# Neighbourhood attention on eight cores: the score matmuls of four heads in one burst, read by VectorE in one burst

## Chip, cores, metric

One Trainium2 chip, eight cores, one program. Two images are split over the cores: cores 0 to 3 work on image 0, cores 4 to 7 on image 1. The metric is the device time of the slowest core in microseconds (us), lower is better.

## What is computed

Input x is (2, 128, 64, 64) float32. After a group norm, layer 0 is a neighbourhood attention with a residual MLP, layer 1 a causal linear attention with a mixture of experts. The change lies in the neighbourhood attention alone:

```python
# 4 heads of 32 channels, a window of 7 x 7 keys around each of 64 x 64 queries
q = qkv[0] * DH ** -0.5
attn = einsum('bnhwd,bnhwijd->bnhwij', q, Kw) + rpb[:, bih, biw]
attn = softmax(attn.reshape(..., 49))
out = einsum('bnhwij,bnhwijd->bnhwd', attn, Vw)
```

## The kernel before, in words

The attention stage covers 64 rows of an image in eight **bands** m of 8 rows. A band has 8 **steps** s, so there are 64 steps, called g = 8m + s. A step is one head (g % 4) for one half of the band's width. Steps 4n to 4n+3 are the four heads of one half, called a **quad** n here. Each step holds 32 queries in each of four strips (128 partitions), in two halves t of 140 keys each. The order on each engine is written out by hand in a loop over g; engines meet by semaphores.

What a step needs, in the order of the data:

- PE `scores`: Q times KEY. Each matmul is a 32 x 32 tile of the array (row group = head, column group = strip), 140 columns, float32. The four heads have one bank each, SP[0] to SP[3]. A call makes two heads (16 matmuls) ahead of every even step, for steps g+6 and g+7. It waits until VectorE has read the two banks.
- VectorE `score`: bank plus bias table `tab` into S, with the minimum in `smin`; two instructions a step. It runs at step g for step g+4.
- ScalarE `exps`: exponential into E with its sum in `esum`, two instructions, at step g for g+3.
- VectorE `recip` at step g for g+2; GpSimd multiplies E by it into the frame FR (L912) and raises `normed`.
- PE `turn`: four transposes of FR into PP[g % 2]; needs `normed`, and PP[g % 2] empty, that is the copy of step g-2.
- `store_pt`: copy of PP into PT, at step g for step g-1. ScalarE has three of four; VectorE has the steps with g % 4 == 3, so it makes this copy in its steps g % 4 == 0, behind that step's `recip`, `score` and `store_q`.
- PE `weigh`: PT times V into OP, for a whole quad, at g % 4 == 1 right behind `turn`. It needs all copies of that quad. ScalarE's `store_attn` (L1027) empties OP at s == 2.

S, E, FR and the small tiles beside them have DEEP = 5 buffers. Other work is threaded through the same loops. PE makes the queries of band m+2 in bank QP at s == 7; VectorE stores them (`store_q`, L333) at s == 0. PE makes the projection (`project`, s == 3) and its product with w1 (`project_w1`, s == 5) of the band before, both in QP. VectorE takes statistics at s == 3 to 6 and adds the residual (`first_residual`, L213) at s == 6, for which it waits for `project_w1`. GpSimd does three adds of 128 x 512 and two powers a band.

Of the kernel before, what the change touches and what calls it, by code (L numbers as in the profile page):

```python
# [17 lines left out]
HEADS, DH, K = 4, 32, 7  # L18
# [21 lines left out]
T = BLK // P  # L40
OWN = NBLK // SHARES
FAR = 1.0e30
DEEP = 5
HALF = STRIPS // 2
PTS = 2 * HEADS

LEAD = dict(scores=6, score=4, exps=3, recip=2)
LAG = dict(pt=1, weigh=2)
VG = BLK // P
SLICES = YH * PW // CHK  # L50
# [12 lines left out]
def wait(eng, sem, value):  # L63

    if value > 0:
        eng.wait_ge(sem, value)


def build(nc, x, xt, kept, prep, rows, rpb, laT, expw, rw, rb, expb, own, out):
    ctx = ExitStack()  # L70
    with ctx:
# [252 lines left out]
        def queries(pe, bank, m):  # L324

            r0 = m * BROWS + PADT
            nc.tensor.matmul(bank[:], WQ[:], Y[:, r0:r0 + BROWS, R:R + W].rearrange("p r (s c) -> p s r c", c=QC),
                             start=True, stop=True).then_inc(q_made, 1)
# [17 lines left out]
        def keys(pe, bank, m):  # L346
            nc.tensor.matmul(bank[:], WK[:], Y[:, m * BROWS + PADT:(m + 1) * BROWS + PADT, R:R + W],
                             start=True, stop=True).then_inc(k_made, 1)
# [485 lines left out]
        with ExitStack() as mem:  # L834
# [59 lines left out]
            def strips_of(g):  # L894

                return range(HALF * (g // HEADS % 2), HALF * (g // HEADS % 2 + 1))
# [51 lines left out]
            @block.vector  # L948
            def _(dve):
                def score(g):  # L950
                    if g < PAIRS:
                        m, h = g // STRIPS, g % HEADS
                        wait(dve, s_made, g + 1)
                        wait(dve, exp_done, 2 * (g - DEEP + 1))
                        for t in range(2):
                            nc.vector.tensor_tensor_reduce(  # L956
                                S[:, g % DEEP, t, :], SP[h][:, t * NK:(t + 1) * NK],
                                tab[:, g // HEADS % 2, row_class(m, t), h, :], 1.0, 3.0e38,
                                ALU.add, ALU.min, smin[:, g % DEEP, t:t + 1]).then_inc(scored, 1)

                def recip(g):
                    if g < PAIRS:
                        wait(dve, exp_done, 2 * (g + 1))
                        wait(dve, normed, g - DEEP + 1)
                        nc.vector.reciprocal(erec[:, g % DEEP, :], esum[:, g % DEEP, :]).then_inc(rec_done, 1)  # L965

                for g in range(LEAD["score"]):
                    score(g)
                    if g == 1:
                        store_q(dve, QP, 1)  # L970
                    if g < LEAD["recip"]:
                        recip(g)
                earlier_out(dve)
                for g in range(PAIRS):
                    m, s = pair(g)
                    recip(g + LEAD["recip"])
                    score(g + LEAD["score"])
                    if s == 0 and 1 <= m < NBLK - 1:
                        wait(dve, s_made, STRIPS * m)
                        store_q(dve, QP, m + 1)  # L980
                    if not on_act(g - LAG["pt"]):
                        store_pt(dve, g - LAG["pt"])

                    if m >= 2 and s == BEFORE[m][0]:
                        sample(dve, 3, m - 2, rT[:, m - 2], "x1_ready")
                    if 1 <= m <= IN_NA and s == 4:
                        sample(dve, 2, m - 1, QP, "p_made")
                    if 1 <= m <= IN_NA and s == 5:
                        gather(dve, 2, m - 1)
                    if m == NBLK - 1:  # L990
                        if s == 4:
                            stats(dve, 4, 0, QP, "u_turned")
                        if s == 5:
                            stats(dve, 2, m - 1, PROJECTED, "p_made")
                        if s == 6:
                            layer_end(dve, QP, 0)
                        if s == 7:
                            stats(dve, 5, 0, xT[:, 0], "t0_ready")
                    if m >= 2 and s == BEFORE[m][1]:
                        gather(dve, 3, m - 2)  # L1000
                    if 1 <= m <= IN_NA and s == 6:
                        first_residual(dve, QP, m - 1)
                    if m >= 3 and s == 1:
                        offset(dve, 3, m - 3)
                    if m == NBLK - 1 and s == BEFORE[m][3]:
                        offset(dve, 3, m - 2)
                for g in range(PAIRS, PAIRS + LAG["pt"]):
                    if not on_act(g - LAG["pt"]):
                        store_pt(dve, g - LAG["pt"])
                first_residual(dve, PROJECTED_W1, NBLK - 2)  # L1010
# [46 lines left out]
            def _(pe):  # L1057
                mm = nc.tensor.matmul

                def scores(g):  # L1060

                    if g < PAIRS:
                        m = g // STRIPS
                        wait(pe, q_ready, m + 1)
                        if m >= NBLK - 2:
                            pe.wait_ge(k_stored, NBLK)
                        wait(pe, scored, 2 * (g + 1 - HEADS + 1))
                        for t in range(2):
                            r0 = BROWS * m + QR * t
                            for j, s in enumerate(strips_of(g)):  # L1070
                                for h in (g % HEADS, g % HEADS + 1):
                                    hs = slice(h * DH, (h + 1) * DH)
                                    ins = mm(SP[h][j * NQ:(j + 1) * NQ, t * NK:(t + 1) * NK], Q[hs, m % 2, 2 * s + t, :],  # L1073
                                             KEY[hs, r0:r0 + KR, s * QC:s * QC + KC], start=True, stop=True,
                                             tile_position=(h * DH, j * NQ))
                                    if t == 1 and j == HALF - 1:
                                        ins.then_inc(s_made, 1)

                def turn(g):
                    wait(pe, normed, g + 1)  # L1080
# [23 lines left out]
                                         tile_position=(0, h * DH))  # L1104
                    ins.then_inc(pv_done, 1)

                for g in range(0, LEAD["scores"], 2):
                    if g == HEADS:

                        queries(pe, QP, 1)  # L1110
                    scores(g)
                pe.wait_ge(q_ready, 2)
                keys(pe, QP, NBLK - 1)
                for g in range(PAIRS):
                    m, s = pair(g)
                    if g % 2 == 0:
                        scores(g + LEAD["scores"])
                    turn(g)
                    if m == 0 and s in LATE_V:

                        pe.wait_ge(k_stored, NBLK)
                        pe.wait_ge(v_stored, LATE_V[s])
                        values(pe, QP, LATE_V[s])
# [740 lines left out]
```

## Time and profile before

| | |
|---|---|
| median of 3 runs | 273.72 us (272.44 to 280.46) |
| the profiled execution | 274.83 us |
| its span, slowest core (7) | 273.0 us |
| spans of the cores | 269.4, 271.9, 270.3, 270.1, 269.6, 270.8, 272.7, 273.0 |
| attention stage on core 7 | 56.6 to about 165 us |

A time such as 122.15 is microseconds from the start of the span of core 7. PE is TensorE (PEld its weight loads), DVE VectorE, ACT ScalarE, POOL GpSimd. A float32 matmul shows as two records, a transpose as one. A line of the timeline merges like instructions: start, time from the first start to the last end, engine, source line, what is written from what, and how many; in square brackets, the idle time of the engine before it and what ended that. As the tail of one matmul overlaps the next, the distance from one start to the next tells what a piece costs PE.

### The profile page before, as it was taken

The page shows a single profiled execution, that of the slowest core. Times are in us where ns is not written, and L with a number is a line of the kernel's source. Part 1 is how long each engine was busy: PE and PEld are TensorE (multiplying, and loading weights), DVE is VectorE, ACT ScalarE, POOL GpSimd, SP SyncE. Part 2 cuts the span into 40 slices and gives each one's busy share as a digit, 9 for nine tenths or more (in the row PEclk, how much of TensorE's full clock was granted, in tenths as well). Part 3 has the DMA queues.
Part 4 walks back from the last instruction along what each step waited for, and adds up shares of the span by engine and source line. Part 5 has one row for each costly group of instructions (what it writes and reads, how often), then busy time and mean ns, then how long its engine had stood idle before and what let it go on. Part 6 is the DMA issues. An engine that isn't in the chain of part 4 may idle for free. (4 is left out here: it accounts for less than half of the span.)

```text
span 273.0 us, 9118 instructions; the slowest of 8 cores (269.4 to 273.0 us)
## 1 busy us (share of the span) xinstructions
PE 228.5 (84%) x3186; PEld 168.7 (62%) x3186; DVE 192.8 (71%) x1010; ACT 174.7 (64%) x523; POOL 152.8 (56%) x208
## 2 busy tenths in 40 slices
PE   0266598978999999899998888949998887999994
PEld 0264385726686868586867675829887764854341
DVE  0779988245677878878888675885878734766984
ACT  1021288949997978778799945846886555253643
POOL 4264794039667888878797862584544530021453
PEclk9999999999999999999999999997999997999988
DMA  6994135442333322410000000000000000000002
GB/s 141 286 326 140 45 129 174 134 123 74 107 104 87 86 81 76 151 31 4 2 6 4 4 2 0 2 1 1 2 0 4 0 0 0 2 1 0 1 0 78
DMA packets 18867, 16.44 MB, mean 60 GB/s; under 512 B 2869, under 2 KB 17158, under 8 KB 18822
## 3 DMA queue, kind: packets, MB, share of 16 engines
q1 hardware_dynamic: 18688, 15.86, 19.9%
q8 instruction: 25, 0.41, 0.6%
q14 instruction: 20, 0.16, 0.2%
q10 hardware_dynamic: 134, 0.02, 0.1%
HBM read 11.66 MB, written 4.20 MB: 58 GB/s over the span
## 5 line engine op out<-in xcount | busy, mean ns | idle before, releaser
L1020 ACT ACTIVATE E<-S,smin 128x140 f32<-128x140 f32 x128 | 51.1, 404 | 4.4 <-DVE smin L956 3.7
L912 POOL TENSOR_TENSOR FR<-E,erec 128x280 f32<-128x280 f32 x64 | 41.5, 654 | 17.6 <-DVE erec L965 17.1
L169 POOL TENSOR_TENSOR rs<-ve,halfneg 128x4 f32<-128x4 f32 x32 | 33.0, 1030 | 29.9 <-DVE ve L161 29.7
L1087 PE MATMUL PP<-keep,FR 128*112 128x128 f32 (+2 forms) x256 | 36.2, 278 | 3.9 <-DVE PT L945 2.2
L956 DVE CUSTOM_DVE_ANT_0 S<-SP,tab 128x140 f32<-128x140 f32 x128 | 33.0, 295 | 8.1 <-PE SP L1073 7.6
L945 ACT ACTIVATE PT<-PP 112x512 f32<-112x512 f32 x48 | 28.3, 590 | 14.8 <-PE PP L1087 14.8
L1087 PEld LDWEIGHTS PP<-keep,FR 128*112 128x112 f32 (+2 forms) x256 | 26.7, 127 | 12.8 <-issue 6.8
L1073 PE MATMUL SP<-KEY,Q 32*32 32x140 f32 x1024 | 23.4, 288 | 2.5 <-PEq L377 1.2
L1020 ACT ACTIVATION_READ_ACCUMULATOR E<-S,smin 128x1 f32 x128 | 24.5, 192 | 0.0
L1073 PEld LDWEIGHTS SP<-KEY,Q 32*32 32x32 f32 x1024 | 14.0, 103 | 13.1 <-issue 10.8
L965 DVE RECIPROCAL erec<-esum 128x2 f32<-128x2 f32 x64 | 10.2, 160 | 13.0 <-ACT E L1020 12.3
L1102 PE MATMUL OP<-PT,V 112*32 112x64 f32 x1024 | 17.6, 220 | 1.3 <-issue 1.3
L1102 PEld LDWEIGHTS OP<-PT,V 112*32 112x32 f32 x1024 | 15.1, 110 | 4.2 <-issue 4.0
L554 POOL TENSOR_TENSOR trs<-tve,halfneg 128x4 f32<-128x4 f32 x8 | 8.4, 1048 | 10.8 <-DVE tve L722 10.8
L1471 POOL TENSOR_TENSOR half<-prod 128x256 f32<-128x256 f32 x8 | 5.8, 730 | 15.0 <-ACT prod L1509 15.0
L1465 POOL TENSOR_TENSOR rs<-ve,halfneg 128x4 f32<-128x4 f32 x2 | 2.0, 1008 | 21.1 <-DVE ve L1585 21.1
L237 ACT ACTIVATE att<-rT,nb,rs 128x128 f32<-128x128 f32 x32 | 13.7, 484 | 0.0
L358 PEld LDWEIGHTS VP<-WV,Y 128*112 128x112 f32 x72 | 9.7, 191 | 4.1 <-issue 4.0
L158 DVE BATCH_NORM_AGGREGATE mvs<-bn 128x2 f32<-128x6 f32 x128 | 11.8, 153 | 0.2 <-issue 0.2
L279 DVE SCALAR_TENSOR_TENSOR xT<-Z,rs,xT 128x128 f32<-128x128 f32 x28 | 7.9, 344 | 5.2 <-PE Z L184 3.4
L631 DVE BATCH_NORM_STATS2 stat<-att 128x6 f32<-128x512 f32 x8 | 5.1, 685 | 8.7 <-DMA att<-in_x 8.7
L945 DVE COPY PT<-PP 112x512 f32<-112x512 f32 x16 | 10.9, 684 | 0.4 <-PE PP L1087 0.4
(321 smaller groups left out, 602.6 us busy)
## 6 DMA issues: line engine op xcount, KB each, us to landing
V<-values SPq DMA_DIRECT2D x72, 56.0 KB
att<-in_x SPq DMA_DIRECT2D x4, 512.0 KB, 8.9
xT<-in_xt SPq DMA_DIRECT2D x4, 512.0 KB, 13.3
values<-vtok SPq DMA_DIRECT2D x9, 224.0 KB, 3.0
tab<-bias_table SPq DMA_DIRECT2D x8, 210.0 KB
bias_table<-far SPq DMA_DIRECT2D x3, 210.0 KB
EW<-in_expw SPq DMA_DIRECT2D x1, 512.0 KB
out<-oT SPq DMA_DIRECT2D x4, 128.0 KB, 1.8
```

What stands on the lines that cost most here:

```text
L158: inc(nc.vector.bn_aggr(mvs[k][:, d, t, :], bn[k][:, d, t, :]), f"mv{k}")
L169: inc(nc.gpsimd.tensor_tensor(rs[k][:, m, :], ve[k][:, m % 2, :], halfneg[:], ALU.pow), f"rs{k}")
L237: inc(nc.scalar.activation(xn[:, m % 2, tile(t)], rT[:, m, tile(t)], ACT.Identity, bias=nb[3][:, m, t:t + 1], scale=rs[3][:, m, t:t + 1]), ...
L358: ins = nc.tensor.matmul(bank[0:CHK, tile(n)], Yflat[:, j * CHK:(j + 1) * CHK], WV[:], start=True, stop=True)
L912: nc.gpsimd.tensor_tensor(frames[:, g % DEEP], E[:, g % DEEP], erec[:, g % DEEP, :].unsqueeze(2).broadcast_to([P, 2, NK]), ALU.mult).then_ ...
L945: ins = nc.scalar.activation(dst, src, ACT.Copy) if on_act(g) else nc.vector.tensor_copy(dst, src)
L956: nc.vector.tensor_tensor_reduce(S[:, g % DEEP, t, :], SP[h][:, t * NK:(t + 1) * NK], tab[:, g // HEADS % 2, row_class(m, t), h, :], 1.0, ...
L965: nc.vector.reciprocal(erec[:, g % DEEP, :], esum[:, g % DEEP, :]).then_inc(rec_done, 1)
L1020: nc.scalar.activation(E[:, g % DEEP, t, :], S[:, g % DEEP, t, :], ACT.Exp, bias=smin[:, g % DEEP, t:t + 1], scale=-1.0, accum_out=esum[:, ...
L1073: ins = mm(SP[h][j * NQ:(j + 1) * NQ, t * NK:(t + 1) * NK], Q[hs, m % 2, 2 * s + t, :], KEY[hs, r0:r0 + KR, s * QC:s * QC + KC], start=Tru ...
L1087: ins = nc.tensor.transpose(PP[g % 2][0:keys_in, at:at + P], FR[:, g % DEEP, begin:begin + keys_in], ident)
L1102: ins = mm(OP[hs, 2 * NQ * s:2 * NQ * (s + 1)], V[:, m + c, s, hs], PT[:, (HEADS * n + h) % PTS, c, :, j * NQ:(j + 1) * NQ], start=c == 0, ...
```

## The change

PE makes the scores of a whole quad in one call, now with four row groups (heads) instead of two, 32 matmuls with one semaphore step at the end. The calls stand behind `turn` at g % 4 == 2, for quad g // 4 + 2, and each waits until VectorE has read all four banks. VectorE reads the four banks in one burst of eight instructions at g % 4 == 0, for steps g+4 to g+7, behind that step's `recip` and ahead of `store_q` and `store_pt`. In the prologue the reciprocals come behind all four scores. DEEP goes from 5 to 6, so one more FR buffer is zeroed by GpSimd (L908) in the first band.

```diff
-DEEP = 5
+DEEP = 6
-LEAD = dict(scores=6, score=4, exps=3, recip=2)
+LEAD = dict(exps=3, recip=2)
 # VectorE
                 def score(g):
-                        wait(dve, s_made, g + 1)
+                        wait(dve, s_made, g // HEADS + 1)
-                for g in range(LEAD["score"]):
+                for g in range(HEADS):
                     score(g)
                     if g == 1:
                         store_q(dve, QP, 1)
-                    if g < LEAD["recip"]:
-                        recip(g)
+                for g in range(LEAD["recip"]):
+                    recip(g)
                 earlier_out(dve)
                 for g in range(PAIRS):
                     m, s = pair(g)
                     recip(g + LEAD["recip"])
-                    score(g + LEAD["score"])
+                    if g % HEADS == 0:
+                        for h in range(HEADS):
+                            score(g + HEADS + h)
                     if s == 0 and 1 <= m < NBLK - 1:
-                        wait(dve, s_made, STRIPS * m)
+                        wait(dve, s_made, 2 * m)
                         store_q(dve, QP, m + 1)
                     if not on_act(g - LAG["pt"]):
                         store_pt(dve, g - LAG["pt"])
 # TensorE
-                def scores(g):
-                    if g < PAIRS:
-                        m = g // STRIPS
+                def scores(n):
+                    if n < PAIRS // HEADS:
+                        m = n // 2
                         wait(pe, q_ready, m + 1)
-                        wait(pe, scored, 2 * (g + 1 - HEADS + 1))
+                        wait(pe, scored, 2 * HEADS * n)
-                            for j, s in enumerate(strips_of(g)):
-                                for h in (g % HEADS, g % HEADS + 1):
+                            for j, s in enumerate(strips_of(HEADS * n)):
+                                for h in range(HEADS):
-                                    if t == 1 and j == HALF - 1:
-                                        ins.then_inc(s_made, 1)
+                        ins.then_inc(s_made, 1)
-                for g in range(0, LEAD["scores"], 2):
-                    if g == HEADS:
-                        queries(pe, QP, 1)
-                    scores(g)
+                scores(0)
+                queries(pe, QP, 1)
                 pe.wait_ge(q_ready, 2)
                 keys(pe, QP, NBLK - 1)
+                scores(1)
                 for g in range(PAIRS):
                     m, s = pair(g)
-                    if g % 2 == 0:
-                        scores(g + LEAD["scores"])
                     turn(g)
+                    if g % HEADS == 2:
+                        scores(g // HEADS + 2)
```

## Rows read from the trace of the kernel before

**Rows 1.** The page, busy time of each engine over the span.

```profile
PE 228.5 (84%) x3186; PEld 168.7 (62%) x3186; DVE 192.8 (71%) x1010; ACT 174.7 (64%) x523; POOL 152.8 (56%) x208
```

**Rows 2.** Busy time by engine in one band: window, length, engines, granted clock, DMA.

```profile
125.45:138.06 12.61, 12.24 (x316) 9.37 (x308) 10.40 (x67) 10.21 (x40) 10.72 (x15) 1.00 0.01 4
```

**Rows 3.** Timeline of PE over one band: start, length, work, count.

```profile
122.15 0.72 PE L1073 MATMUL SP<-KEY,Q 32*32 32x140 f32 x32
122.80 1.08 PE L1087 MATMUL PP<-keep,FR 128*112 128x128 f32 x8
123.72 1.15 PE L327 MATMUL QP<-Y,WQ 128*128 128x512 f32 x2
124.80 0.72 PE L1073 MATMUL SP<-KEY,Q 32*32 32x140 f32 x32
...
126.47 0.62 PE L1087 MATMUL PP<-keep,FR 128*112 128x128 f32 x4 [0.37 <-DVE PT L945]
127.03 1.10 PE L1102 MATMUL OP<-PT,V 112*32 112x64 f32 x64
128.06 0.72 PE L1073 MATMUL SP<-KEY,Q 32*32 32x140 f32 x32
128.71 1.08 PE L1087 MATMUL PP<-keep,FR 128*112 128x128 f32 x8
129.64 0.38 PE L178 MATMUL QP<-bias,ones 96*128 96x512 bf16 x1
...
130.84 0.72 PE L1073 MATMUL SP<-KEY,Q 32*32 32x140 f32 x32
131.49 1.09 PE L1087 MATMUL PP<-keep,FR 128*112 128x128 f32 x8
132.51 1.10 PE L1102 MATMUL OP<-PT,V 112*32 112x64 f32 x64
...
134.75 0.72 PE L1073 MATMUL SP<-KEY,Q 32*32 32x140 f32 x32
```

**Rows 4.** Timeline of VectorE, the same band.

```profile
122.31 1.13 DVE L213 SCALAR_TENSOR_TENSOR rT<-QP,rs,rT 128x128 f32<-128x128 f32 x4 [0.70 <-issue]
123.36 0.15 DVE L965 RECIPROCAL erec<-esum 128x2 f32<-128x2 f32 x1
...
124.98 0.75 DVE L333 TENSOR_SCALAR Q<-QP,bq 128x512 f32<-128x512 f32 x1 [0.53 <-PE QP L327]
125.65 0.68 DVE L945 COPY PT<-PP 112x512 f32<-112x512 f32 x1
...
129.61 0.17 DVE L965 RECIPROCAL erec<-esum 128x2 f32<-128x2 f32 x1 [0.37 <-ACT E L1020]
...
130.18 0.69 DVE L945 COPY PT<-PP 112x512 f32<-112x512 f32 x1
```

**Rows 5.** Timeline of ScalarE, the same band.

```profile
128.19 0.60 ACT L1027 ACTIVATE att<-OP 128x512 f32<-128x512 f32 x1
128.69 0.40 ACT L1020 ACTIVATE E<-S,smin 128x140 f32<-128x140 f32 x1
```

**Rows 6.** Timeline of VectorE in the prologue: first and last of four score instructions in a row.

```profile
60.54 0.28 DVE L956 CUSTOM_DVE_ANT_0 S<-SP,tab 128x140 f32<-128x140 f32 x1
...
61.20 0.30 DVE L956 CUSTOM_DVE_ANT_0 S<-SP,tab 128x140 f32<-128x140 f32 x1
```

**Rows 7.** Score matmuls started in 101.9:102.1 and in 101.9:102.2: count, ns min/median/max.

```profile
L1073 PE MATMUL SP<-KEY,Q x8: 305/307/308, 102.0 to 102.0; 32*32 32x140 f32 x8
L1073 PE MATMUL SP<-KEY,Q x16: 280/294/308, 102.0 to 102.2; 32*32 32x140 f32 x16
```

**Rows 8.** Timeline of PE: a wait of `scores` in the prologue, a gap in a later burst.

```profile
59.64 0.72 PE L1073 MATMUL SP<-KEY,Q 32*32 32x140 f32 x32 [0.62 <-DVE smin L956]
...
115.73 0.44 PE L1073 MATMUL SP<-KEY,Q 32*32 32x140 f32 x7 [0.44 <-issue]
```

**Rows 9.** Timeline of GpSimd in the first band: zeroing one FR buffer.

```profile
65.11 0.57 POOL L908 MEMSET FR<- 128x574 f32 x1
```

## The prediction

> **What bounds the kernel now.** I read the page first [rows 1]: TensorE is busy 84% of the span and no other engine over 71%. That share is a mean over stages, so I looked at the stage that the change touches. One band of eight steps takes 12.61 us [rows 2], and in it PE is busy 12.24 us, GpSimd 10.72, VectorE 10.40, ScalarE 10.21. The windows 86.78:99.38 and 99.38:111.99 gave the same lengths and loads, so the stage is in a steady rhythm of about 12.6 us a band. Then I read PE's timeline over a band [rows 3]. The reader should see pieces that touch: each start is the start before it plus what that piece costs. The only wait is in front of the second `turn` of the band, 0.37 us idle and put down to VectorE's copy of PT. So PE sets the pace today, with one link of VectorE in its path. The question is what PE's saved time meets next, and that needs the order of VectorE.
>
> **The scores on PE.** A call costs PE 0.65 us from its start to the next piece (128.06 to 128.71) [rows 3]; a band has four, 2.6 us. Its 32 records of about 0.28 us would take 9 us one after another; they take 0.72. Eight have started in the first tenth, sixteen in the next [rows 7], so the eight tiles of a call (two row groups, four column groups) run side by side in four rounds. From the first start to the last is 0.72 - 0.28 = 0.44 us, so a round costs some 0.13 us. With sixteen tiles I take the same four rounds, with eight more starts at about 7 ns (8 starts within 0.1 us give at most 12 ns): 0.70 us for four heads instead of 2 x 0.65. That saves 0.6 us of PE a quad, 9.6 us over 16 quads, if nothing else comes in between. If four row groups don't run beside each other, a quad costs 1.30 as now and saves nothing; the nearest row is the pair of row groups that does overlap, so I take 0.70 and keep 1.30 for a rival.
>
> The Trainium skill ("TensorE: Matmul & The Clock Gate", Part 3: Packing small matmuls) puts the span of a pack at one matmul plus about 4 ns for each further tile and tells of 16 tiles packed so. By that the burst would be some 0.67 us. This trace shows eight tiles overlapping; none here shows sixteen.
>
> **What the burst does to VectorE.** This is the costly part. Score instructions follow each other every 0.22 us (60.54 to 61.20 for three) [rows 6], so eight take 1.78 us. VectorE's total work is unchanged. But the burst stands at g % 4 == 0, and behind it in the same queue is the copy of PT of step g-1 which `turn` of step g+1 and the `weigh` behind it need, and at s = 0 `store_q` too. Before, only one step's score (0.44 us) stood there. Let me walk one band; times are after PE's start of scores at 122.15, that is, 0 is the moment at which the `project_w1` of the band ends on PE, less 0.08.
>
> Before: `turn` of s = 1 starts at 126.47 - 122.15 = 4.32. Its chain is: end of `queries` (124.87), Q 124.98, PT 125.65, `turn` 0.82 later at 126.47 [rows 3, 4].
>
> After, first half (quad switch at s = 0). PE: `turn` 0.44 (half of two turns less their tail, 123.72 - 122.80 = 0.92), scores 0.70, all ended at about 1.2; `turn` of s = 7; `queries` started at 1.6 and ended at 2.75; `turn` of s = 0 ended near 3.2. VectorE: `first_residual` is held to `project_w1` as now, from 0.16 to 1.21 (122.31 to 123.36) [rows 4]; two reciprocals at 0.07 to 0.08; the burst 1.36 to 3.14; Q, which finds its queries ready, 0.67 (124.98 to 125.65); PT at 3.81, `turn` of s = 1 at 3.81 + 0.82 = 4.63. That is 0.31 **later** than before, although PE was free from 3.2 on. The wait on `queries` (0.53 us [rows 4]) goes; a wait of about 1.4 us of PE on PT takes the place of 0.37.
>
> After, second half (switch at s = 4). From `turn` of s = 1: `weigh` starts 0.56 later and ends 1.10 after that [rows 3]; ScalarE empties OP (128.19) and makes two exponentials; VectorE's reciprocal of step 6 waits for these at 129.61, which is 3.14 after `turn` [rows 4, 5]. It stands just ahead of the burst. So: reciprocal 4.63 + 3.14 = 7.77, burst 7.88 to 9.66, PT, `turn` of s = 5 at 10.48. PE alone would be there at 9.5: `turn` and `weigh` to 6.2, `turn` 0.44, scores 0.70, `turn` 0.44, `project` 1.20 (129.64 to 130.84), `turn` 0.44 [rows 3], so it stalls about 1 us. Before, `turn` of s = 5 started 0.56 ahead of `weigh` at 132.51, at 9.80. From there to the end of the band is 134.75 - 131.95 = 2.80 us, and this stays: 10.48 + 2.80 = 13.28 against 12.60. **A band gets 0.68 us longer**, 0.31 and 0.37, and PE's 1.2 us are waited away.
>
> What waits behind: GpSimd's FR of the steps after a burst has its reciprocal some 1.3 us later. It worked two steps ahead of PE and has 12.61 - 10.72 us of room a band [rows 2], so I cost that at nothing; were it late, `turn` would take up to 0.6 us a band more. ScalarE has its scores for four steps at once, and waits only for the first of a burst, which comes 0.45 us after its start; nothing. The sixth buffer lets the burst run: its fourth score needs the exponentials of only five steps back. Only one wait covers four banks now, and PE meets it long after VectorE read them (3.14 against 6.8; 9.66 against 13.7): nothing.
>
> **The ends.** Five band changes have `store_q` and a full walk (from s = 1 of band 1 to s = 1 of band 6): 5 x 0.68 = 3.4 us. The next one has no Q: its first half loses 0.67 of the chain, 0.31 - 0.67 = -0.36, but today's order has no Q there either, so I take -0.15 for it and +0.37 for the other half: +0.2 (bounds 0 and 0.4). First band: GpSimd zeroes one buffer more, 0.57 us [rows 9], and the first band's last switch costs 0.31 as above; a wait of PE on single banks, 0.62 us [rows 8], goes. I take +0.5, bounds -0.6 and +0.9. Last band: no scores are left in it from s = 0 on, and it waits on ScalarE; 0. One burst is cut: its last 7 records start at 115.73, behind 0.44 us of idle time that the profile can't place [rows 8], and it ends 0.86 us late. The timelines of cores 6 and 7, the slowest, show this, those of cores 0 and 2 don't; PE with time to spare may hide it: I take 0, bound -0.9. The stages after are unchanged and shift. Granted clock is 1.00 in the band [rows 2]; PE stays well occupied, nothing.
>
> Sum: 3.4 + 0.2 + 0.5 = +4.1 us. The profiled execution took 274.83 us, 273.0 of them span, so it would be 278.9. It lies 1.1 us above the median of 273.72; on the median the sum is **277.8 us**, 1.5% slower. Within this case 275.0 to 280.8: bounds of the ends, and 0.3 us a band of my walk.
>
> **Rivals.**
>
> (a) *PE stays the bound.* If VectorE were ahead enough that PT is never late, the full 0.6 us a quad comes off: 273.7 - 9.6 = 264.1, or 267 with part of it in the ends. For it: PE is 97% busy in a band. Against: it needs the copy of PT to leave VectorE 1.1 us before the walk allows. 0.13.
>
> (b) *The walk is too hard on it.* Half of each stall is absorbed, as by a reciprocal of step 6 that is ready when the burst could first start, and the gap at 115 us goes: the loss of the walk turns into a gain of up to 0.4 us a band: 270 to 274.5, taken as 272. For it: ScalarE's share has 2.4 us of room a band. Against: today's order already shows that reciprocal waiting, 0.37 us. 0.17.
>
> (c) *Slower still: four row groups don't overlap*, the change doing on PE nothing of what it says. Then a quad's scores end 0.6 us later. It decides from the point at which they end behind VectorE's reciprocals: at s = 6 the burst starts at about 1.75 instead of 1.36, at s = 2 at about 8.1 instead of 7.88. That is some 0.5 us a band more, +3 us: 281. For it: no row shows more than two row groups at once. Against: eight tiles overlap without a trace of contention, and each head has its own bank. 0.15.
>
> (d) My forecast, 277.8: 0.55.
>
> A rule of the Trainium skill speaks on this: "TensorEngine Tiling (Array Packing)", PSUM Bottleneck, says that packing speeds up the array and not the emptying of PSUM, which may then be what binds. Here it does so by position in a queue, not by sum: VectorE's 128 score instructions are 28 us of a stage of 108. As a pure matter of sums it would let all 9.6 us through; as queues go, none.
>
> **How the numbers follow.** 2% (5.5 us: below 268.2, above 279.2) is about what a measurement of this kernel can tell from no change. Faster by more: (a), and a sliver of (b), 0.14. Slower by more: most of (c) 0.13, and the upper part of (d), 0.16, together 0.29. Between: 0.57. The range holds 8 in 10 if it leaves out (a) and the outer edge of (c): 269 to 282.
>
> **What the profile after would show.** One burst of 64 score records of about 0.77 us (1.4 means (c)). Eight score instructions of VectorE in a row, 1.78 us. Bands of about 13.3 us instead of 12.61 and PE's busy share in them down from 97% to some 82 to 85%. Behind PE's idle time: VectorE's PT, twice a band, 1.4 and 1 us. In front of the burst at s = 4, VectorE waiting on ScalarE's E. No wait of `scores` on VectorE past the prologue. I am wrong if bands are shorter than 12.5 us, if GpSimd's FR ends PE's waits, or if PE's waits on PT sum to under 1 us a band.

## Result: 5% slower, and the profile after

The changed kernel takes 288.88 us in the median (286.91 to 296.92), the kernel before on the same chip 273.31. The ratio is 1.053, with a 95% interval of 1.047 to 1.059. The forecast was 277.8 us in a range of 269 to 282: the direction was right, the size forecast was a quarter of the real one. The profiled execution took 286.98 us, 285.2 of them span on core 4, the slowest. Core 4 had 269.6 before, so I compare that core with itself: +15.6 us, and 14.8 of these lie between the starts of the first score matmul and of the last `weigh` of the attention stage (106.8 us before, 121.7 after). It is the core that lost most: on the others the stage is 11.2 to 14.1 us longer. In some executions, whatever the kernel, the cores of one die (0 to 3 or 4 to 7) run at a lower granted clock and take longer; ratios are taken from executions without this, bands from cores without it, and a time without a ratio stands for a run where too few such executions were left.

The page of after shows PE's share down from 84% [rows 1] to 79%. The lines are busy time, and the queue that brings instructions (packets, MB, share of the DMA engines' time).

```profile
PE 226.5 (79%) x3186; PEld 166.6 (58%) x3186; DVE 192.3 (67%) x1010; ACT 175.8 (62%) x523; POOL 153.1 (54%) x209
...
q8 instruction: 25, 0.41, 0.6%
```

Next the six bands of core 4, each from `turn` of s = 1 to the next one (columns as in [rows 2]: window, length, PE, PEld, DVE, ACT, POOL, granted clock, DMA share, GB/s).

```profile
76.10:89.89 13.79, 11.77 (x308) 9.04 (x309) 8.99 (x56) 10.45 (x41) 8.55 (x11) 1.00 0.28 80
89.89:104.93 15.04, 12.08 (x309) 9.08 (x309) 10.23 (x66) 10.46 (x40) 10.69 (x13) 1.00 0.30 85
104.93:121.69 16.76, 13.13 (x309) 9.44 (x309) 10.36 (x67) 9.70 (x37) 10.71 (x13) 0.91 0.29 80
121.69:136.98 15.29, 13.44 (x308) 10.29 (x309) 10.30 (x67) 10.94 (x43) 10.75 (x13) 0.88 0.02 5
136.98:150.65 13.67, 11.78 (x309) 9.06 (x309) 10.32 (x67) 10.40 (x41) 10.71 (x13) 1.00 0.01 3
150.65:164.65 14.00, 11.34 (x310) 9.10 (x311) 9.65 (x65) 11.39 (x41) 10.70 (x13) 1.00 0.02 4
```

The fifth, 13.67 us, is the band without a disturbance; it was 12.61 [rows 2]. The reader should see two things: every band is a good microsecond longer, and four of the six are longer still, by 0.3 to 3.1 us. The first of these is what was forecast (13.28), the second was not. PE's timeline in the regular band:

```profile
136.98 0.62 PE L1088 MATMUL PP<-keep,FR 128*112 128x128 f32 x4 [1.32 <-DVE PT L945]
...
139.14 1.12 PE L1075 MATMUL SP<-KEY,Q 32*32 32x140 f32 x64
140.19 0.65 PE L1088 MATMUL PP<-keep,FR 128*112 128x128 f32 x4
...
142.93 0.62 PE L1088 MATMUL PP<-keep,FR 128*112 128x128 f32 x4 [0.53 <-DVE PT L945]
...
145.63 0.60 PE L1088 MATMUL PP<-keep,FR 128*112 128x128 f32 x4
146.16 1.14 PE L1075 MATMUL SP<-KEY,Q 32*32 32x140 f32 x64
147.23 0.65 PE L1088 MATMUL PP<-keep,FR 128*112 128x128 f32 x4
...
150.65 0.62 PE L1088 MATMUL PP<-keep,FR 128*112 128x128 f32 x4 [1.35 <-DVE PT L945]
```

PE now waits for VectorE's PT twice a band, 1.3 and 0.5 us, where it waited once for 0.37 [rows 3]. And a quad of scores costs 1.05 to 1.07 us from its start to the next piece, not the 0.70 that I took. PE is busy 86% of this band (11.78 of 13.67 us). VectorE over the same band:

```profile
140.12 0.17 DVE L965 RECIPROCAL erec<-esum 128x2 f32<-128x2 f32 x1 [2.05 <-ACT E L1022]
140.30 0.30 DVE L956 CUSTOM_DVE_ANT_0 S<-SP,tab 128x140 f32<-128x140 f32 x1
...
142.09 0.68 DVE L945 COPY PT<-PP 112x512 f32<-112x512 f32 x1
...
147.36 0.30 DVE L956 CUSTOM_DVE_ANT_0 S<-SP,tab 128x140 f32<-128x140 f32 x1 [0.22 <-PE SP L1075]
...
149.16 0.75 DVE L333 TENSOR_SCALAR Q<-QP,bq 128x512 f32<-128x512 f32 x1
149.82 0.68 DVE L945 COPY PT<-PP 112x512 f32<-112x512 f32 x1
```

From burst to PT copy it is 142.09 - 140.30 = 1.79 us, as forecast (1.78), and the reciprocal ahead of it waits for ScalarE's exponentials, as [rows 4] showed in little. The other burst waits 0.22 us for the scores themselves.

The bands that are longer still hold bursts of PE that are **cut in two**. Three stretches of core 4:

```profile
92.06 0.47 PE L1075 MATMUL SP<-KEY,Q 32*32 32x140 f32 x16
93.49 0.97 PE L1075 MATMUL SP<-KEY,Q 32*32 32x140 f32 x48 [0.96 <-issue]
...
114.15 0.96 PE L1075 MATMUL SP<-KEY,Q 32*32 32x140 f32 x47
117.46 0.48 PE L1075 MATMUL SP<-KEY,Q 32*32 32x140 f32 x17 [2.35 <-issue]
...
122.69 1.94 PE L1103 MATMUL OP<-PT,V 112*32 112x64 f32 x64
...
152.81 0.73 PE L1075 MATMUL SP<-KEY,Q 32*32 32x140 f32 x34
154.32 0.53 PE L1075 MATMUL SP<-KEY,Q 32*32 32x140 f32 x30 [0.79 <-issue]
```

All cores show such gaps, behind the same counts of records: 47 and 34 on every core, 25 on all but core 4, 16 on all but cores 2 and 6, with 0.15 to 2.35 us of idle time each; core 0 has one more, behind 38. That is three to five a core, 30 in all. [rows 8] had one, of 0.44 us. What lies around the longest gap, as busy time (the view of the bands) and the instruction queue in 115:116.3:

```profile
119.00:122.00 3.00, 2.25 (x8) 1.17 (x7) 2.47 (x15) 1.54 (x8) 0.31 (x1) 0.50 0.00 0
122.00:125.00 3.00, 3.00 (x70) 2.45 (x69) 0.95 (x5) 1.26 (x4) 3.00 (x4) 0.50 0.02 5
```

```profile
q8 instruction: 1, 0.02, 4.6%
```

One packet of instructions is on its way inside the gap: it starts at 115.20 and has landed at 116.14, and PE goes on at 117.46, 1.32 us later. So it is with every cut. In all 30 of the changed kernel PE goes on 1.2 to 1.6 us after a packet of this queue has landed, whether the gap before was 0.15 or 2.35 us. PE stands still because its next instructions are late. From 119 to 125 us PE's clock is granted at 0.50, 1.2 instead of 2.4 GHz, behind that gap of 2.35 us: `weigh` takes 1.94 us instead of 1.10.

**Where core 4's time went**, from rows: the first band, from `turn` of s = 0 to `turn` of s = 1 a band later, 12.89 us before and 15.21 (60.89 to 76.10) after: +2.3. Core 4 before:

```profile
61.45 1.09 PE L1087 MATMUL PP<-keep,FR 128*112 128x128 f32 x8
...
74.34 0.62 PE L1087 MATMUL PP<-keep,FR 128*112 128x128 f32 x4 [0.37 <-DVE PT L945]
```

Six bands of 13.67 instead of 12.61: +6.4. What the six have above 13.67 (0.12, 1.37, 3.09, 1.62, 0 and 0.33): +6.5, against 0.2 before. Sum 15.0, and the stage is 14.8 longer: the prologue ahead of the first `turn` is 0.5 shorter, and the last stretch, behind the sixth band, 0.3 longer. On the other cores the six bands stand 3.1 to 5.4 us above six of 13.67.

### The profile page after: what moved, and what is told of

It reads as the page before. It is cut to its first block and busy times, and to the rows that moved or that the text cites. A ratio compares the mean times of both kernels' runs of the same rounds, so it can differ in the third digit from the quotient of the medians.

```text
span 285.2 us, 9101 instructions; the slowest of 8 cores (280.6 to 285.2 us)
## 1 busy us (share of the span) xinstructions
PE 226.5 (79%) x3186; PEld 166.6 (58%) x3186; DVE 192.3 (67%) x1010; ACT 175.8 (62%) x523; POOL 153.1 (54%) x209
## 5 line engine op out<-in xcount | busy, mean ns | idle before, releaser
L1088 PE MATMUL PP<-keep,FR 128*112 128x128 f32 (+2 forms) x256 | 41.2, 285 | 15.6 <-DVE PT L945 12.2
L1088 PEld LDWEIGHTS PP<-keep,FR 128*112 128x112 f32 (+2 forms) x256 | 27.9, 131 | 28.9 <-issue 14.3
L956 DVE CUSTOM_DVE_ANT_0 S<-SP,tab 128x140 f32<-128x140 f32 x128 | 30.0, 299 | 17.0 <-PE SP L1075 15.7
L965 DVE RECIPROCAL erec<-esum 128x2 f32<-128x2 f32 x64 | 9.0, 156 | 23.5 <-ACT E L1022 20.3
L1075 PE MATMUL SP<-KEY,Q 32*32 32x140 f32 x1024 | 18.7, 290 | 5.3 <-issue 4.1
L1103 PE MATMUL OP<-PT,V 112*32 112x64 f32 x1024 | 18.4, 226 | 1.3 <-issue 1.3
L1075 PEld LDWEIGHTS SP<-KEY,Q 32*32 32x32 f32 x1024 | 11.7, 103 | 11.9 <-issue 10.3
L1103 PEld LDWEIGHTS OP<-PT,V 112*32 112x32 f32 x1024 | 15.8, 114 | 4.3 <-issue 4.2
L237 ACT ACTIVATE att<-rT,nb,rs 128x128 f32<-128x128 f32 x32 | 13.7, 483 | 0.0
L1470 POOL TENSOR_TENSOR half<-prod 128x256 f32<-128x256 f32 x8 | 5.8, 725 | 13.9 <-ACT prod L1508 13.9
L945 DVE COPY PT<-PP 112x512 f32<-112x512 f32 x16 | 10.9, 684 | 0.0
L544 POOL TENSOR_TENSOR rT<-xT,wide_rows 128x512 f32<-128x512 f32 x8 | 10.9, 1361 | 0.0
## 6 DMA issues: line engine op xcount, KB each, us to landing
xT<-in_xt SPq DMA_DIRECT2D x4, 512.0 KB, 12.4
```

The lines of the kernel that those rows point to most:

```text
L237: inc(nc.scalar.activation(xn[:, m % 2, tile(t)], rT[:, m, tile(t)], ACT.Identity, bias=nb[3][:, m, t:t + 1], scale=rs[3][:, m, t:t + 1]), ...
L544: nc.gpsimd.tensor_tensor(tiled(rT[:, m, :]), tiled(xT[:, m, :]), wide_row("scale"), ALU.mult).then_inc(xs_ready, 1)
L945: ins = nc.scalar.activation(dst, src, ACT.Copy) if on_act(g) else nc.vector.tensor_copy(dst, src)
L956: nc.vector.tensor_tensor_reduce(S[:, g % DEEP, t, :], SP[h][:, t * NK:(t + 1) * NK], tab[:, g // HEADS % 2, row_class(m, t), h, :], 1.0, ...
L1088: ins = nc.tensor.transpose(PP[g % 2][0:keys_in, at:at + P], FR[:, g % DEEP, begin:begin + keys_in], ident)
L1103: ins = mm(OP[hs, 2 * NQ * s:2 * NQ * (s + 1)], V[:, m + c, s, hs], PT[:, (HEADS * n + h) % PTS, c, :, j * NQ:(j + 1) * NQ], start=c == 0, ...
```

## Experiments

A band is always the distance between two `turn` of s = 1 as above. Theory 1 is the forecast's own (VectorE's burst ahead of the PT copy), theory 2 puts it on PE's burst. Kernels with the burst of scores on VectorE keep the changed prologue.

**e1, the copy ahead of the burst.** The changed kernel with one step moved on VectorE.

```diff
                     recip(g + LEAD["recip"])
+                    if not on_act(g - LAG["pt"]):
+                        store_pt(dve, g - LAG["pt"])
                     if g % HEADS == 0:
                         for h in range(HEADS): score(g + HEADS + h)
...
-                    if not on_act(g - LAG["pt"]):
-                        store_pt(dve, g - LAG["pt"])
```

> The changed kernel with VectorE's copy of PT (store_pt) put ahead of its burst of eight score instructions; nothing else. Theory 1 (order on VectorE): the waits of PE on PT, 1.3 to 1.4 and 0.5 to 0.6 us a band in the changed kernel, go; a regular band falls from 13.65 to about 11.7 to 12.2 us, some 1.5 to 2 us for six bands, 9 to 12 us off the changed kernel: 276 to 280. Theory 2 (instruction supply): the idle gaps inside the score bursts are a separate loss, they stay at the same record counts (after 16, 47, 25 and 34 records) and may grow, as PE has less waiting in which to catch up; then the total stays above 276. Rival (GpSimd or ScalarE takes over as the bound): bands stay at 13 us or more with waits on FR or on ScalarE's PT: 283 to 286.

Measured: 279.01 us in the median against 275.42, ratio 1.020 (1.012 to 1.028): six tenths of the loss is undone. Its profile is read on cores 0 to 5. Bands are 12.1 to 13.0 us, but for the fourth, which holds a cut and takes 13.8 to 17.7; no wait on PT is left, and in its place PE waits for GpSimd. The last stretch, from the `weigh` behind the last `turn` of s = 1 to the last `weigh`, is 13.9 us (15.2 on core 3), where the changed kernel has 12.1. The cut at record 25, of 115 us, is there still. Core 0:

```profile
92.75 0.65 PE L1087 MATMUL PP<-keep,FR 128*112 128x128 f32 x4 [0.88 <-POOL FR L912]
...
114.07 0.50 PE L1074 MATMUL SP<-KEY,Q 32*32 32x140 f32 x25
116.43 0.90 PE L1074 MATMUL SP<-KEY,Q 32*32 32x140 f32 x39 [1.86 <-issue]
```

The expectation had all cuts stay. But those at 16 and 47 are gone from all six cores and the one at 34 from four, though PE's stream of instructions is the changed kernel's to the last one. So a border inside a dense burst isn't enough for a cut; the packet must also come late. Theory 1 stands with 1.0 to 1.5 us a band of the 13.67, and it is not all.

**e2, VectorE's burst alone.** The kernel before, PE's pairs left as they are, VectorE's burst and DEEP 6 put in.

```diff
-                    score(g + LEAD["score"])
+                    if g % HEADS == 0:
+                        for h in range(HEADS): score(g + HEADS + h)
```

> VectorE's burst and the sixth buffer alone: PE makes scores for two heads ahead of every even step as in the kernel before. Theory 1 (order on VectorE): the waits on PT are there nearly in full, and PE has not its shorter scores, so regular bands take 13.2 to 13.8 us: +4 to +7 us on the kernel before, 277 to 281. Theory 2 (the quad of 128 PE instructions starves PE of instructions): no gaps inside the bursts but the one after 25 records of today, so the kernel is clearly faster than the changed one. Rival (the whole loss lies in PE's quads): within 1 us of the kernel before, 273 to 275.

Measured: 304.01 us, ratio 1.112 (1.106 to 1.118), far outside what was expected. Bands are 15.6 to 18.7 us, 17.1 on core 4, where 13.2 to 13.8 was expected. Worse than both parts together. VectorE's timeline on core 4 says why: the burst meets PE's second pair too early and stands in its middle, and everything behind it stands too; PE waits on PT for up to 1.9 us.

```profile
83.02 0.30 DVE L956 CUSTOM_DVE_ANT_0 S<-SP,tab 128x140 f32<-128x140 f32 x1 [0.94 <-PE SP L1075]
...
91.04 0.30 DVE L956 CUSTOM_DVE_ANT_0 S<-SP,tab 128x140 f32<-128x140 f32 x1 [1.17 <-PE SP L1075]
```

```profile
77.85 0.62 PE L1089 MATMUL PP<-keep,FR 128*112 128x128 f32 x4 [1.90 <-DVE PT L945]
```

No burst of scores is cut here; but the granted clock of core 4 is 0.89 in 93:109 and 0.91 in 109:127, so it fell here without any cut of a burst. As the burst stands in PE's second pair, e2 doesn't show what VectorE's burst costs by itself.

**e3, PE's quad alone.** The changed kernel with VectorE's score put back at one step a time.

```diff
-                    if g % HEADS == 0:
-                        for h in range(HEADS): score(g + HEADS + h)
+                    score(g + HEADS)
```

> PE's quad (and the sixth buffer) alone: VectorE reads one head a step as in the kernel before, so PE must wait for the fourth bank each time. Theory 1: waits on PT shrink to the 0.4 us of before, but PE waits for the bank of the fourth head (scored), 0.5 to 2 us twice a band: 276 to 284. Theory 2: gaps of 0.7 us and more inside the bursts at the same record counts as in the changed kernel on most cores, and a burst of 1.05 us instead of 0.70 even where there is no gap. Rival (gaps and the long burst come only with VectorE's burst): bursts of 0.7 to 0.8 us and no gaps.

Measured: 285.1 us in the profiled execution, spans 280.0 to 283.3, a little above what was expected (276 to 284). Bands are 14.24. PE now waits in front of its scores until VectorE has read the fourth bank, besides the wait on PT (core 3):

```profile
87.89 1.10 PE L1073 MATMUL SP<-KEY,Q 32*32 32x140 f32 x64 [1.45 <-DVE smin L956]
...
92.17 0.62 PE L1086 MATMUL PP<-keep,FR 128*112 128x128 f32 x4 [1.17 <-DVE PT L945]
```

PE's burst is 1.10 us long here too: its length doesn't come from VectorE. The cuts were expected at the same counts on most cores. Only the one at 34 is left, on all eight, with 0.56 to 0.87 us of idle time (core 4):

```profile
150.53 0.53 PE L1073 MATMUL SP<-KEY,Q 32*32 32x140 f32 x30 [0.59 <-issue]
```

So each half of the change is a loss by itself, one larger than the whole's and one, by a single execution, nearly as large.

**e4, a shift by 64 instructions.** The changed kernel; ahead of the stage PE gets 16 float32 matmuls of one column, 64 instructions with their weight loads (32 records of matmuls).

```diff
+                for _ in range(16):
+                    mm(TB[0][:, 0:1], ident, v("bp"), start=True, stop=True)
```

> The changed kernel with 16 one-column matmuls (64 instructions of TensorE) ahead of the stage; they cost under 2 us. Theory 2 (the gaps mark the borders of 256-instruction loads of 16 KB): every gap moves 64 instructions earlier in the program, so 32 score records earlier: the one after 47 records comes after 15, the one after 34 after 2, and those after 16 and 25 fall out of the bursts into the turn or weigh ahead, or vanish; new ones may come late in other bursts. Rival (the gaps belong to the work at that time, such as transfers of V or waits): they stay after 16, 47, 25 and 34 records.

Measured: 298.91 us in one execution, read on cores 0, 1, 4 and 5. The cut at record 47 of the tenth burst is at record 15 of the same burst, exactly 32 earlier (core 1):

```profile
120.19 0.47 PE L1077 MATMUL SP<-KEY,Q 32*32 32x140 f32 x15
120.98 0.98 PE L1077 MATMUL SP<-KEY,Q 32*32 32x140 f32 x49 [0.32 <-issue]
```

Those that were at 16 and 25 have left their bursts, 34 would now be at 2 and isn't seen, and new ones stand at 44, 53 and 62 of other bursts. So a cut belongs to a place in PE's **instruction stream**, not to an event of the kernel. Between record 47 of one burst and record 25 of the next there are 17 + 4 + 2 + 4 + 4 + 64 + 4 + 25 = 124 records, 248 instructions with their weight loads, and a few waits. PE has 2 x 3,186 instructions and the instruction queue brought 25 packets: one in 255, if all are PE's. By this count the cuts stand where one packet ends and the next begins, and here too PE goes on 1.2 to 1.6 us after a packet has landed.

**e5, scores in halves.** The changed kernel, the t = 0 half of a quad behind `turn` at g % 4 == 2, the t = 1 half behind the next `turn`.

```diff
                     if g % HEADS == 2:
-                        scores(g // HEADS + 2)
+                        scores(g // HEADS + 2, (0,))
+                    if g % HEADS == 3:
+                        scores(g // HEADS + 2, (1,))
```

> The changed kernel with each quad's scores issued in two halves of 64 instructions (32 records): t = 0 behind the turn at g % 4 == 2, t = 1 behind the next turn. Same matmuls, VectorE as changed. Theory 2 (PE's instructions come too slowly for a burst of 128): each half costs 0.45 to 0.5 us from its start to the next piece, together 0.9 to 1.0 instead of 1.05, and the gaps of about 1 us shrink or move, being no longer behind weigh and in one run of instructions; 2 to 5 us less than the changed kernel, 284 to 287. Rival (the second half of a burst is slow because the same tiles are reused with t = 1): a half of its own shows the same slow cadence. Theory 1 (order on VectorE) alone: the scores end 0.3 us later, so 1 to 3 us slower than the changed kernel, 290 to 292.

Measured: 298.17 us, 294.6 in the profiled execution, spans 288.7 to 292.8. It is slower than both the 284 to 287 of theory 2 and the 290 to 292 of theory 1 alone. A half costs 0.46 us from its start to the next piece, so a quad costs 0.92 instead of 1.05, and only one burst on one core was cut. But the scores are complete one `turn` later, VectorE's burst starts later, and PT with it (core 0):

```profile
90.05 0.62 PE L1090 MATMUL PP<-keep,FR 128*112 128x128 f32 x4 [1.85 <-DVE PT L945]
...
92.57 0.77 PE L1076 MATMUL SP<-KEY,Q 32*32 32x140 f32 x32
```

```profile
92.00:95.30 3.30, 3.30 (x73) 1.69 (x71) 0.20 (x2) 2.42 (x10) 3.00 (x4) 0.52 0.30 87
```

The clock halved again, now behind a wait of 1.85 us on PT without any cut, and 32 records of scores took 0.77 us instead of 0.53. Not every such wait does this: behind the one of 1.86 us that ends at 106.16 on the same core the clock stays at 1.00. On this core the bands without a fall of the clock take 14.8 and 15.2 us, those with one 16.1 and 16.4. The repair of PE's burst makes the kernel slower as long as theory 1's queue stands.

**e6, both repairs**, e5 and e1 in one kernel.

> Both repairs: VectorE's copy of PT ahead of its burst, and the scores in two halves. If losses add up (order on VectorE 1.1 to 1.5 us a band, instruction supply the rest): bands of 11.8 to 12.3 us, 268 to 274, at or below the kernel before. Rival (GpSimd's FR and VectorE's late reciprocals hold the pace): bands stay at 12.6 and the time at 276 to 279, as with the copy moved alone.

Measured: 276.56 us in the median, 271.27 the lowest; 273.67 in the profiled execution, with spans of 266.3 to 271.8. Most bands are 11.5 to 12.4 us, a good microsecond under the changed kernel's regular one; one core of eight has a cut in its scores, and on three an idle gap of 0.42 to 1.71 us stands ahead of the product with w1. What ends PE's only wait of a band is GpSimd:

```profile
104.00 0.65 PE L1089 MATMUL PP<-keep,FR 128*112 128x128 f32 x4 [0.46 <-POOL FR L912]
```

**e7, one buffer more alone**: the kernel before with `DEEP = 6`.

> The kernel before with DEEP = 6 alone. One more FR buffer to zero (0.57 us of GpSimd in the first band), nothing else on a path: within 1 us of the kernel before. Rival (the buffers' place or number matters): more than 2 us off.

Measured: ratio 0.999 (0.991 to 1.008), bands 12.61. The sixth buffer costs nothing that this can tell.

**e8, the kernel before with the copy first**: the edit of e1 made in the kernel before, ahead of `score` and `store_q`.

> The kernel before with VectorE's copy of PT ahead of that step's score and store_q. Theory 1 (the copy's place in VectorE's queue is what PE waits for): the stall of 0.56 us at s = 1 of each band goes, so bands fall from 12.60 to 12.05 to 12.2 us and the time by 2.5 to 3.5 us, to 270 to 271. Rival (another wait comes last 0.3 us behind it, VectorE's score for ScalarE's exponentials): 0 to 1.5 us.

Measured: ratio 0.991 (0.984 to 0.998). The band is 12.05 instead of 12.61, and PE is busy in all of it (core 3):

```profile
86.00:98.05 12.05, 12.05 (x310) 9.41 (x309) 9.89 (x67) 10.32 (x40) 10.70 (x14) 1.00 0.29 83
```

**e9, both repairs and one add of GpSimd later**: e6 with the add that stood at s == 4 of GpSimd's queue, right ahead of the FR that PE waits for at s = 5.

```diff
-                    if s == 4:
+                    if s == 5:
```

> Both repairs (copy of PT ahead of the burst, scores in two halves), and GpSimd's third add (shift_x, 1.27 us) moved from s = 4 to s = 5, behind FR of step 5. In the run with both repairs PE waited 0.5 to 0.7 us a band for that FR. If it was the add that held it, bands fall from 12.1 to 11.5 to 11.7 us and the time by 2 to 3 us, to 268 to 270. Rival (FR was held by VectorE's late reciprocal): bands stay at 12.1.

Measured: 273.11 us against 279.09 in the median of all executions, 267.95 the lowest; ratio 0.983 (0.975 to 0.991). It is faster than both kernels, than the one before by 1.7%. Spans are 264.0 to 267.3, the six bands are 11.5 to 11.7 us on all cores, but for the sixth (11.15) and one of 12.1, and no burst is cut anywhere. A band's load and PE's pieces on core 4:

```profile
99.40:111.10 11.70, 11.54 (x324) 8.57 (x316) 10.12 (x68) 10.03 (x41) 10.70 (x14) 1.00 0.30 83
```

```profile
112.35 0.52 PE L1075 MATMUL SP<-KEY,Q 32*32 32x140 f32 x32
112.81 0.65 PE L1089 MATMUL PP<-keep,FR 128*112 128x128 f32 x4
```

Its last stretch is longer than before: 13.4 us against 11.84, with PE waiting 1.4 and 0.8 us for GpSimd's FR, and 15.0 on cores 3 and 4. What the bursts themselves are worth over the moved copy is 11.68 against e8's 12.05 us a band; by their times e8 and e9 can't be told apart (0.984 to 0.998 and 0.975 to 0.991). The moved add was not run in the kernel before, but e8's band leaves PE no wait for it to take away.

**e10, bulk loads elsewhere**: e1 with the loads of LW (192 KB) and EW (512 KB), which are issued last in SP's queue at about 111 us, issued behind the 45th load of V, at about 93 us.

> The changed kernel with the copy of PT ahead of the burst, and the two large late loads (LW 192 KB, EW 512 KB) issued behind the 45th load of V (some 90 us) instead of the last (112 us). Theory (the long gap of 2 to 3.8 us at about 115 us is PE waiting for a 16 KB load of its instructions that stands behind EW in the DMA engines): that gap shrinks to 1 us or less or goes, and one of like size may come near 90 us if a border of a load falls there; 273 to 277. Rival (the gap is PE's own pace, a burst on a border): it stays at record 25 with 1.9 us or more.

Measured: 276.12 us, ratio 1.010 (1.006 to 1.015) against e1's 1.020, whose interval it touches; so the cuts have to decide. The loads moved: the DMA engines are busy 0.86 in 93:96 of core 0, and 0.25 in 111:114, where e1 has 0.79. In e1 all six cores read have the cut at record 25, with 1.6 to 3.5 us of idle time; now five of eight have none, core 0 among them, and the others have 0.5 to 1.6 us. The packet of instructions behind it starts at 113.4 to 116.1 us in e1, and at 110.7 to 111.7 on the five cores without a cut here. Core 0's burst, whole:

```profile
114.78 1.12 PE L1075 MATMUL SP<-KEY,Q 32*32 32x140 f32 x64
```

So the bulk loads make this packet of instructions later. They aren't all of it: three cores keep the cut, e9 has the loads at the old place and no burst cut, and at record 25 of the changed kernel, near 122 us, the loads are long over. What decides when a packet starts stays open.

**e11, smaller loads**: e9 with EW in eight loads of 64 KB, each behind the one before.

> As the kernel with both repairs and the add moved, with EW brought in as eight loads of 64 KB, each issued when the one before has landed. If the bulk of EW delays PE's instructions, the one long band (13 to 14 us on some cores) falls to the others' 11.5 to 12.1 and the slowest core gains 1 to 2 us: 266 to 269. Rival: no difference within 0.5 us.

Measured: ratio 0.984 (0.978 to 0.990), spans 263.7 to 267.1: no difference from e9. The long band that was to be repaired is one of e6; e9 has none.

**e12, the same on the kernel before**: e8 with the split loads.

> The kernel before with the copy of PT ahead of that step's score and with EW in eight loads. The band of 12.4 to 14.1 us at 115 us falls to 12.05 on all cores; 1 us less than with the copy alone, 268 to 270. Rival: no difference.

Measured: ratio 0.987 (0.977 to 0.997), within the interval of e8's 0.991. On cores 0 to 5 the spans are 265.1 to 268.7, against 265.5 to 268.9 in e8. The fourth band is 12.06 to 12.65 us, where e8 has 12.05 to 14.1, so it didn't fall to 12.05 everywhere; core 0 waits 2.4 us for GpSimd later on instead. The split can't be told from no change.

## Why the prediction was wrong, step by step

**What bounds the kernel: right.** PE set the pace and VectorE's PT copy was the link next to it. e8 shows that this link alone cost 0.56 us a band before.

**PE's cost of a quad: wrong.** I took 0.70 us, bounds 0.70 and 1.30; it is 1.05. The starts of one burst, by the tile view in 146.15:146.265, 146.15:146.45 and 146.15:146.60:

```profile
L1075 PE MATMUL SP<-KEY,Q x16: 302/304/306, 146.2 to 146.3; 32*32 32x140 f32 x16
```

```profile
L1075 PE MATMUL SP<-KEY,Q x32: 275/291/306, 146.2 to 146.4; 32*32 32x140 f32 x32
```

```profile
L1075 PE MATMUL SP<-KEY,Q x33: 275/280/306, 146.2 to 146.5; 32*32 32x140 f32 x33
```

Sixteen records start in 0.11 us, where [rows 7] had eight in the first tenth, and they last no longer: four row groups do run side by side, and rival (c) is refuted. So do the next sixteen. Then one record follows in 0.15 us, and the last 31 take 0.42 us more, about 14 ns each (the burst ends at 146.16 + 1.14 and its last record is 0.28 long, so it starts at 147.02). I had scaled the rounds, and the second half of the burst doesn't run in rounds. The same 64 records in two pieces, as in e5 and e9, cost 0.92, and the piece with t = 1 no more than the other, so it isn't the second use of the tiles. Of the 0.35 us that I was short, this gives back 0.13; why a piece of 32 records costs 0.46 is not shown. The Trainium skill ("TensorE: Matmul & The Clock Gate", Part 3, The mechanism) gives PE a reorder window 64 deep. 32 records and their 32 weight loads make 64, and the speed changes there; that the window is the cause is an inference, which no run here isolates.

**The walk on VectorE: right as a mechanism**, and nearly in size. With 0 at `turn` of s = 6 (145.63), the burst started at 1.73 where I had 1.36, and `turn` of s = 1 at 5.02 where I had 4.63. From there to `turn` of s = 5 it is 5.95 (5.85), and 2.70 from that to the end (2.80). So 13.67 - 13.28 = 0.39 us a band is one term: VectorE's burst waits for scores that are complete 0.37 us late, in the half where nothing else holds it. In the other half the wait on ScalarE covers that: the reciprocal came 3.14 us after `turn` of s = 1, exactly as before. The wait there, forecast at 1 us, is only 0.53, since PE itself has less to spare with the longer burst. Rival (c) had the price of late scores about right (1.75) for a reason that is not this one.

**The first band: wrong in size.** +0.5 with a bound of 0.9 was forecast for the ends, and this end alone took 2.3. I priced the prologue by one wait that goes and one buffer more. But its reciprocals now stand behind four scores, and GpSimd's first FR starts at 59.84 us, after 3.65 us of waiting for the reciprocal (58.35 and 2.08 before), although PE's first `turn` starts earlier than before (60.89, not 61.45). From there GpSimd has no pause until 73 us, and PE waits for it:

```profile
64.27 0.65 PE L1088 MATMUL PP<-keep,FR 128*112 128x128 f32 x4 [0.96 <-POOL FR L912]
...
69.25 0.65 PE L1088 MATMUL PP<-keep,FR 128*112 128x128 f32 x4 [1.39 <-POOL FR L912]
```

**The gap at 115 us, "I take 0, bound -0.9": the step that failed worst.** I saw it [rows 8], noted that the profile can't place it, and asked only whether it would go. It was the one row that showed PE out of instructions, and the trace could place it: a packet of the instruction queue landed at 114.24 us on core 7, and PE went on at 115.73, 1.49 us later, as in every cut of the changed kernel. There three to five cuts a core came of one at most. That longer bursts meet more packet borders and use up faster what lies ready is my reading and not shown: e1 and e3 have the same bursts and one or two cuts a core. With **"granted clock: nothing"** they make 6.3 us of core 4's 15 (6.5 less 0.2 before). Of these, 1.62 us lie in the band behind the longest gap, whose start ran at half clock: from `turn` of s = 1 to the burst it is 3.84 us (121.69 to 125.53), where the regular band has 2.16 (136.98 to 139.14). The Trainium skill ("Runtime: NRT & Kernel Launch", Instruction fetch mechanics) says that instructions are fetched in blocks of 256 and that crossing a border is mostly hidden. The trace agrees on the 256, and most borders cost nothing here either; where one did, it cost 0.15 to 2.35 us of idle time.

**GpSimd's FR at nothing, one wait for four banks at nothing, the sixth buffer at nothing**: the first holds in regular bands of the changed kernel, where VectorE is late anyway, and not in the first band; with the copy first (e1) it is what PE waits for, 0.9 us at s = 5. The second holds in the changed kernel and would not with VectorE's score at one step a time (e3: 1.45 us). The third is shown (e7).

**The sum** for core 4: forecast 3.6 for the bands and 0.5 for the first; measured 15.0. The miss of 10.9 us is 6.3 of cuts and lost clock, 6 x 0.39 = 2.3 of PE's quad, 1.8 of the first band, and 0.5 of the sixth band, which I had at +0.2 and which this sum counts as a regular one. The rows place this last one better. The cut delays `turn` of s = 5 in the sixth band:

```profile
157.64 0.62 PE L1088 MATMUL PP<-keep,FR 128*112 128x128 f32 x4 [0.66 <-DVE PT L945]
```

It stands 6.99 us behind `turn` of s = 1, against 5.95 in the regular band, and the other half is 0.71 shorter than the regular one. Without its cut this band would be 12.96 us, an estimate, against 12.41 before: +0.55, not +0.2 (bound 0.4), and cuts and clock then make 6.9. By the delay of the next piece the three cuts cost 1.3, 2.7 and 0.9 us, and the half clock 0.4 from `turn` of s = 7 to that of s = 1 and 1.7 up to the next burst: some 4.9 and 2.1, an estimate again. What stays open is why the same packet is late on some cores and in some kernels only.

## What to carry to other kernels

When an operation becomes a burst in an in-order queue, list what is queued behind it and who waits for that, and put what another engine waits for ahead of the burst; here this one line was worth 1.0 to 1.5 us of a 13.7 us band, and 0.56 even in the kernel before. Don't scale the cost of a short burst of tiny matmuls to a long one: measure the long one by itself. When a dense burst shows a gap that ends in "issue", look in the DMA view for a packet of the instruction queue that landed just before the engine went on. Test two coupled parts together as well as alone: here each alone lost 4 to 11% and both lost 5%. With the copy moved both still lost 2%; only with the scores in halves and one add of GpSimd moved as well did they win 1.7%.

## What the runs showed of the hardware that was not expected

Sixteen 32 x 32 tiles ran side by side without slowing each other, their first round starting in 0.11 us. Behind 32 records of a dense burst (64 instructions) the rate fell to about 14 ns a record. PE stood still for 0.15 to 2.35 us at some borders between two packets of instructions, up to 3.5 us with bulk loads just before (e1, 1.6 at most in e10, without them), and went on 1.2 to 1.6 us after a packet had landed. Other borders in the same kind of burst cost nothing. The granted clock fell from 1.00 (2.4 GHz) to 0.50 (1.2 GHz) behind an idle gap of 2.35 us (core 4 of after, from 119 to 125 us) and to 0.52 behind one of 1.85 us (e5, 92.0 to 95.3). Gaps of the same length also left it at 1.00: 1.86 us in e5 (the wait that ends at 106.16), 2.41 us in e1 (core 4, from 112 to 125 us).
